# LayerNorm centred by one matmul and copied out by ScalarE, with all engine orders written anew

## The chip, the cores and the metric

The kernel runs on the eight cores of one Trainium2 chip, one launch, each core on one element of the batch; no core speaks to another. A core has TensorE (PE, with its weight loads shown as PEld), VectorE (DVE), ScalarE (ACT), GpSimd (POOL) and SyncE (SP), which here only issues DMAs. The metric is the device time of the slowest core, in microseconds.

## The reference, cut to what matters

Per core x is 512 tokens of 128 channels. All layers of the stack are computed.

```
xn = layernorm(x)                       # no gain, no bias
s  = causal_attention(xn) @ out_w + out_b        # one head of 128
h  = xn
for layer in range(6):
    t = shift(h)                        # half the channels come from the token before
    q, k, v = split(t @ Wqkv[layer])    # 16 heads of 64
    q, k = rotary(l2norm(q) * q_scale), rotary(l2norm(k) * k_scale)
    o = softmax(8 * q @ k.T, window of 32 and the window before) @ v
    h = o @ Wo[layer] + h
    u = shift(h)
    c = u - mean(u)                     # the centred values: what the change makes otherwise
    n = c / sqrt(mean(c * c) + 1e-5) * ln_g + ln_b
    a, gate = split(n @ W1 + b1)        # 2 x 341
    h = (a * gelu(gate)) @ W2 + b2 + h
out = x + s * silu(h)
```

## The kernel before

Activations lie with the channels on the 128 partitions for the products and with tokens on the partitions for attention. A layer is cut into 4 tiles of 128 tokens, so 6 layers make 24 tile steps, numbered n = 0 to 23. Tile n + 4 is the same tokens in the next layer, and its input is the output of tile n. The work of a tile is spread over a software pipeline of five stages: projection of q, k and v, with squares on ScalarE and rotary products on VectorE (`project`, `square`, `rope`); norms, transposes of q and k, and scores (`sums_of_squares`, `norms`, `join`, `normalise`, `transpose_qk`, `scores`); softmax (`maxima`, `subtract`, `exponentials`, `sums`, `probabilities`); values, output projection and LayerNorm (`values`, `attend`, `residual`, `mean`, `variance`, `standardise`, `affine`); and the feed-forward part (`hidden`, `gelu`, `gated_values`, `ffn_out`, `layer_output`), whose output is the next layer's input (`input_low`, `input_high`).

A slot s holds one stage each of five neighbouring tiles. Slots run from 5 to 24: slot 5 is `filling(s)`, slots 6 to 23 are `steady(s)`, slot 24 is `draining(s)`, which also holds the single-head causal attention (`causal_*`) for the 4 tiles. Each engine has its own three lists of calls, written out by hand; an engine works through its list in order and waits on semaphores for what others make. There is no other order. A call with an index that names no tile does nothing.

PSUM holds `pj` and `sc` for projections and scores, and 4 banks (`ring`) for all else. `BANK` says which banks a kind of job uses in turn, and `JOBS` the order of the jobs, from which a job's wait for the bank's previous user follows (`job`, `released`).

The LayerNorm of tile n goes through these steps: `residual` (VectorE, lines 1291 and 1292) makes ls; `mean(n)` (PE) multiplies ls by `avg`, all of whose elements are 1/128, so that each element of the bank is the mean; `centre` (VectorE, line 1301) writes lc = ls - mean to SBUF; `centred_squares` (ScalarE, line 918) squares lc; `variance` (PE) averages the squares; `variances` (VectorE, line 1247), `deviations` (GpSimd, line 622), `spread` (PE, line 1819), `standardise` (VectorE, line 1309) and `affine` (line 1320) make the input of `hidden`.

The values of attention need V of a window and of the window before. `values_copy(n, r)` (ScalarE, line 799) brings half r of V from PSUM to `v_sb`, and `duplicate_values(n, r)` (SP, lines 503 to 507) copies it from there into the doubled `v` by four DMAs (three for the first tile of a layer). It waits for that copy and for the values of tile n - 1; `values(n, 0)` on PE waits for both halves of tile n. `load_pieces(s, c)` on the same queue loads a quarter of the next layer's weights (`wst`, line 466; `wo_sb`, `wf_sb`, scales), and `next_weights_high` (ScalarE, line 784) makes the high part `w_hi` of them. SP's list in the steady part before:

```
load_pieces(s - 7, 0)
duplicate_values(s - 8, 1)
load_pieces(s - 7, 1)
load_pieces(s - 7, 2)
duplicate_values(s - 7, 0)
load_pieces(s - 7, 3)
```

In its draining list, `duplicate_values(n, 1)` stands ahead of `duplicate_values(n, 0)` for the tiles 17 to 20 and 22.

Of the kernel before, what the change touches and what calls it, by code (L numbers as in the profile page):

```python
# [72 lines left out]
def weight_chunks(s):  # L73
# [9 lines left out]
BANK = {"Q": (3, 0,),  # L83
        "K": (3, 2,),
        "PT": (0, 1,),
        "V": (1, 2,),
# [4 lines left out]
        "A_QKV": (2,),  # L91
        "A_SCORES": (0,),
        "A_PT": (1,),
        "A_MIX": (0,),
        "A_OUT": (1,),
        "MEAN": (1,),
        "VAR": (1,),
        "SPREAD": (3,),
        "ATTN": (1,)}

JOBS = []
for s in SLOTS:
    if s < FIRST + 1:
        JOBS += [("Q", s - 5, 0),
                 ("Q", s - 5, 1),
                 ("K", s - 5, 0),
# [18 lines left out]
                 ("K", s - 3, 1),  # L125
                 ("VAR", s - 5, 0),
                 ("SPREAD", s - 5, 0),
                 ("PT", s - 4, 0),
# [4 lines left out]
                 ("PT", s - 4, 1),  # L133
                 ("OUT", s - 5, 0),
                 ("V", s - 3, 0),
                 ("ATTN", s - 4, 0),
                 ("V", s - 3, 1),
                 ("Q", s - 2, 0),
                 ("MEAN", s - 4, 0),
                 ("Q", s - 2, 1),  # L140
                 ("K", s - 2, 0),
                 ("VAR", s - 4, 0),
                 ("K", s - 2, 1),
                 ("SPREAD", s - 4, 0)]
    elif s < LAST:
        JOBS += [("A_SCORES", s - 14, 0),
                 ("A_QKV", s - 6, 0),
                 ("A_PT", s - 3, 0),
                 ("GATE", s - 5, 0),
                 ("PT", s - 4, 0),  # L150
                 ("A_OUT", s - 5, 0),
                 ("PT", s - 4, 1),
                 ("U", s - 4, 0),
                 ("U", s - 4, 1),
                 ("VALUE", s - 5, 0),
                 ("V", s - 3, 0),
                 ("A_MIX", s - 13, 0),
                 ("OUT", s - 5, 0),
                 ("ATTN", s - 4, 0),
                 ("V", s - 3, 1),  # L160
                 ("Q", s - 2, 0),
                 ("MEAN", s - 4, 0),
# [5 lines left out]
    else:  # L168
        JOBS += [("A_QKV", s - 1, 0),
                 ("GATE", s - 5, 0),  # L170
                 ("PT", s - 4, 0),
                 ("VALUE", s - 5, 0),
                 ("PT", s - 4, 1),
# [4 lines left out]
                 ("A_QKV", s, 0),  # L178
                 ("ATTN", s - 4, 0),
                 ("Q", s - 2, 0),  # L180
                 ("Q", s - 2, 1),
                 ("MEAN", s - 4, 0),
                 ("V", s - 3, 1),
                 ("K", s - 2, 0),
                 ("VAR", s - 4, 0),
                 ("A_SCORES", s - 1, 0),
                 ("K", s - 2, 1),
                 ("SPREAD", s - 4, 0),
                 ("PT", s - 3, 0),
                 ("GATE", s - 4, 0),  # L190
                 ("PT", s - 3, 1),
                 ("VALUE", s - 4, 0),
                 ("U", s - 3, 0),
                 ("U", s - 3, 1),
                 ("V", s - 2, 0),
                 ("A_PT", s - 1, 0),
                 ("OUT", s - 4, 0),
                 ("ATTN", s - 3, 0),
                 ("A_MIX", s - 1, 0),
                 ("Q", s - 1, 0),  # L200
                 ("V", s - 2, 1),
                 ("MEAN", s - 3, 0),
                 ("Q", s - 1, 1),
                 ("K", s - 1, 0),
                 ("VAR", s - 3, 0),
                 ("K", s - 1, 1),
                 ("A_SCORES", s, 0),
                 ("A_OUT", s - 1, 0),
                 ("SPREAD", s - 3, 0),
                 ("A_QKV", s + 1, 0),  # L210
                 ("PT", s - 2, 0),
                 ("GATE", s - 3, 0),
                 ("PT", s - 2, 1),
                 ("VALUE", s - 3, 0),
                 ("V", s - 1, 0),
                 ("U", s - 2, 0),
                 ("U", s - 2, 1),
                 ("A_PT", s, 0),
                 ("OUT", s - 3, 0),
# [3 lines left out]
                 ("MEAN", s - 2, 0),  # L223
                 ("A_MIX", s, 0),
                 ("VAR", s - 2, 0),
                 ("A_QKV", s + 2, 0),
                 ("A_OUT", s, 0),
                 ("SPREAD", s - 2, 0),
                 ("GATE", s - 2, 0),
                 ("PT", s - 1, 0),  # L230
                 ("PT", s - 1, 1),
# [45 lines left out]
def build(nc, x, wqkv, wo, wf, qsc, tabs, masks, eyes, eyes_b, aw, out):  # L277
    with ExitStack() as ctx:  # L278
# [180 lines left out]
        def _(sp):  # L459
# [99 lines left out]
            def filling(s):  # L559
                pass  # L560
# [611 lines left out]
        def _(dve):  # L1172
# [121 lines left out]
            def centre(n):  # L1294
                if not valid(n):
                    return
# [942 lines left out]
```

## Time and profile before

| what | value |
|---|---|
| runs, us | 476.74, 478.64, 478.44; median 478.44 |
| the profiled execution, us | 477.79 |
| its slowest core (6), first to last instruction, us | 475.9 |
| busy on it: PE, VectorE, ScalarE, GpSimd | 88%, 82%, 71%, 68% |
| mean granted clock of TensorE on it | 0.970 |

All readings are of core 6 unless another core is named. Times in rows count from its first instruction. In a row of the timeline, "[0.49 <-DVE xs L1341]" means that the engine stood idle for 0.49 us before it and that the end of line 1341 on VectorE released it. Matmuls of one kind in a row are shown as one row with their count, and the ends of pipelined matmuls are modelled. "SPq" is SyncE's own issuing, not the transfer; PE's granted clock is a share of full speed, 2.4 GHz, so that 0.50 is the lower of its levels, 1.2 GHz. VectorE's sum of squares at line 1219 opens a slot on VectorE, and slots are told by its start.

### The profile page before, as it was taken

How to read it: one execution, taken by the hardware profiler on the slowest of the kernel's cores; microseconds unless marked ns; L12 is line 12 of the kernel's file. 1: busy time of each engine (PE TensorE's matmuls, PEld its weight loads, DVE VectorE, ACT ScalarE, POOL GpSimd, SP SyncE). 2: the span in 40 equal slices, each digit the busy share in tenths (PEclk: the TensorE clock that was granted, in tenths of full speed). 3: DMA queues.
4: the chain of work that ended last, by engine and by line, in shares of the span. 5: the costliest groups of instructions: out<-in, count | busy, mean ns of one | idle time of the engine just before them, and what ended most of it. 6: DMA issues, size and time to landing. Idle time of an engine off the chain costs nothing. (4 is left out here: it accounts for less than half of the span.)

```text
span 475.9 us, 20196 instructions; the slowest of 8 cores (464.7 to 475.9 us)
## 1 busy us (share of the span) xinstructions
PE 420.6 (88%) x8374; PEld 358.5 (75%) x8374; DVE 390.6 (82%) x859; ACT 336.9 (71%) x631; POOL 322.7 (68%) x204
## 2 busy tenths in 40 slices
PE   4776789989999899989999999898979899999974
PEld 4364578878878787877878888786867778879764
DVE  3878679998999899999999999878769598895535
ACT  2355368787787698778779778847768386768764
POOL 3788748796787688679679777948558386557010
PEclk9998899999999999999999999979989799999999
DMA  5723142345224224324422422414133032021210
GB/s 159 184 56 88 28 112 61 100 103 119 77 70 124 69 75 110 86 56 110 117 72 65 125 65 69 129 42 98 37 89 80 13 93 56 17 69 48 68 25 22
DMA packets 32473, 37.89 MB, mean 80 GB/s; under 512 B 5376, under 2 KB 23168, under 8 KB 32384
## 3 DMA queue, kind: packets, MB, share of 16 engines
q1 hardware_dynamic: 32384, 36.62, 29.9%
q8 instruction: 67, 1.10, 1.0%
q14 instruction: 22, 0.18, 0.1%
HBM read 18.25 MB, written 0.26 MB: 39 GB/s over the span
## 5 line engine op out<-in xcount | busy, mean ns | idle before, releaser
L669 POOL TENSOR_TENSOR t<-t,norm_r 128x1024 f32<-128x1024 f32 x48 | 90.6, 1906 | 92.0 <-DVE norm_r L1190 91.4
L660 POOL TENSOR_TENSOR t<-t 128x1024 f32<-128x1024 f32 x48 | 114.0, 2375 | 2.5 <-DVE t L451 2.5
L794 ACT ACTIVATE sq<-pj 128x512 f32<-128x512 f32 x96 | 57.1, 596 | 45.0 <-PE pj L1674 40.1
L1674 PEld LDWEIGHTS ring<-pT,v 64*64 64x64 f32 x2304 | 54.0, 143 | 29.4 <-issue 19.1
L1207 DVE TENSOR_TENSOR t<-pj,rot 128x512 f32<-128x512 f32 x96 | 66.0, 687 | 10.8 <-ACT sq L794 5.9
L1674 PE MATMUL ring<-pT,v 64*64 64x32 f32 x2304 | 59.5, 228 | 16.8 <-DMA v<-v_sb 7.5
L451 DVE TENSOR_TENSOR t<-pj,rot 128x512 f32<-128x512 f32 x96 | 65.3, 681 | 0.0
L1674 PE MATMUL pj<-w_hi,xs_hi 128*128 128x512 f32 x96 | 47.3, 493 | 10.8 <-DVE t L451 9.2
L1707 PE MATMUL ring<-eye,t 128*128 128x128 f32 x384 | 56.2, 281 | 0.0
L1219 DVE TENSOR_REDUCE norm_v<-sq 128x32 f32<-128x2048 f32 x24 | 54.6, 2274 | 0.9 <-ACT sq L794 0.9
L1674 PE MATMUL ring<-pT,v_sb 64*64 64x32 f32 x768 | 52.9, 226 | 0.2 <-issue 0.2
L1674 PE MATMUL ring<-values_sb,wo_sb 128*128 128x128 f32 x384 | 50.6, 286 | 0.0
L1707 PEld LDWEIGHTS ring<-eye,t 128*128 128x128 f32 x384 | 47.3, 149 | 4.0 <-issue 0.8
L679 POOL TENSOR_TENSOR pn<-e,den 128x1024 f32<-128x1024 f32 x24 | 45.7, 1905 | 4.8 <-DVE den L1283 4.8
L1674 PE MATMUL sc<-kT,qT 64*32 64x64 f32 x3072 | 41.2, 224 | 8.7 <-issue 8.7
L799 ACT ACTIVATE v_sb<-ring 128x512 f32<-128x512 f32 x48 | 28.7, 597 | 28.3 <-PE ring L1674 28.2
L1674 PEld LDWEIGHTS ring<-values_sb,wo_sb 128*128 128x128 f32 x384 | 46.7, 198 | 2.2 <-issue 0.6
L1674 PEld LDWEIGHTS sc<-kT,qT 64*32 64x32 f32 x3072 | 35.7, 105 | 14.9 <-issue 14.1
L1674 PE MATMUL ring<-la,wf_sb 128*128 128x128 f32 (+1 forms) x288 | 43.9, 290 | 1.4 <-DVE la L1320 1.4
L1674 PEld LDWEIGHTS ring<-pT,v_sb 64*64 64x64 f32 x768 | 43.7, 144 | 1.1 <-issue 1.1
L622 POOL TENSOR_TENSOR dev_r<-dev_v,power 128x1 f32<-128x1 f32 (+1 forms) x25 | 14.3, 570 | 41.7 <-DVE dev_v L1247 32.1
L638 POOL TENSOR_TENSOR w_lo<-wst,w_hi 128x768 fp32r<-128x768 f32 x22 | 40.1, 1821 | 0.7 <-ACT w_hi L784 0.7
(122 smaller groups left out, 974.3 us busy)
## 6 DMA issues: line engine op xcount, KB each, us to landing
v<-v_sb SPq DMA_DIRECT2D x96, 128.0 KB, 2.4
wst<-wqkv_dram SPq DMA_DIRECT2D x66, 128.0 KB, 3.2
v<-v_sb SPq DMA_DIRECT2D x84, 64.0 KB, 2.1
wo_sb<-wo_dram SPq DMA_DIRECT2D x24, 128.0 KB, 3.0
wf_sb<-wf_dram SPq DMA_DIRECT2D x18, 134.5 KB, 2.6
wf_sb<-wf_dram SPq DMA_DIRECT2D x6, 134.0 KB, 3.6
qsc_sb<-qsc_dram SPq DMA_DIRECT2D x6, 128.0 KB, 4.2
v<-wqkv_dram SPq DMA_DIRECT2D x6, 128.0 KB, 3.9
```

The lines of the kernel that those rows point to most:

```text
L451: return engine.tensor_tensor(t2[:, g, h:h + 512].rearrange("p (h s d) -> p h s d", h=heads, s=2), src.rearrange("p (h s d) -> p h s d", h ...
L622: return nc.gpsimd.tensor_tensor(to, v, power[:].to_broadcast(list(v.shape)), ALU.pow)
L638: nc.gpsimd.tensor_tensor(w_lo[:, layer % 2, cols], staged(layer, c), w_hi[:, layer % 2, cols].bitcast(F32), ALU.subtract).then_inc(w_lo_r ...
L660: nc.gpsimd.tensor_tensor(v, v, t2[:, g, :], ALU.add).then_inc(joined.sem, 1)
L669: nc.gpsimd.tensor_tensor(v, v, norm_r[:, n % NORMS, g * H:g * H + H].unsqueeze(2).to_broadcast([P, H, D]), ALU.mult).then_inc(normed.sem, 1)
L679: nc.gpsimd.tensor_tensor(pn[:], e[:], den[:].unsqueeze(2).to_broadcast([P, H, 2 * W]), ALU.mult).then_inc(probs_ready.sem, 1)
L794: nc.scalar.activation(sq[:, c // 2, h:h + 512], pj[c % 2][:], ACT.Square).then_inc(squared.sem, 1)
L799: nc.scalar.activation(dst, src, ACT.Copy).then_inc(sig.sem, 1)
L1207: nc.vector.tensor_tensor(t1[:, n % 2, g, h:h + 512].rearrange("p (h d) -> p h d", h=heads), bank[:].rearrange("p (h d) -> p h d", h=heads ...
L1219: nc.vector.tensor_reduce(out=norm_v[:], in_=sq[:].rearrange("p g (h d) -> p (g h) d", h=H), op=ALU.add, axis=AX_X).then_inc(reduced.sem, 1)
L1674: return nc.tensor.matmul(to, lhsT, rhs, start=start, stop=stop, skip_group_check=True)
L1707: last = nc.tensor.transpose(bank[:, P * k:P * k + P], t1[:, n % 2, g, c:c + P], eye[:])
```

## The change

`cen`, the identity less `avg`, is made once by VectorE. `mean(n)` multiplies by `cen` in place of `avg`, so that the bank holds the centred values. `centre` is gone from VectorE. ScalarE squares the bank itself, and a new step `centred_out` copies the bank to lc, for which `standardise` now waits. `VAR` moves to the bank behind `MEAN`, bank 3. Banks and jobs get a new plan. All engines' lists are written anew.

In the steady part: PE has the mean ahead of the transposes of q, and the first two scores at the end of the slot rather than at the start of the next. VectorE loses `centre`; `affine` goes to the next slot's start. ScalarE's copy of V's first half goes from before the exponentials to behind `input_high`, `centred_squares` and `centred_out` go ahead of the query copies, and the weights' high part is made one slot earlier. SyncE gets one block of loads, then the second half of one tile and the first half of the next. The fill and the drain are other lists altogether; the cut below has what the prediction speaks of.

```diff
+            dve.wait_ge(s_norm, 16)
+            dve.wait_ge(s_avg, 1)
+            nc.vector.tensor_tensor(cen[:], eye[:], avg[:], ALU.subtract).then_inc(s_cen, 1)
...
-            def centre(n):
-                ...
-                nc.vector.tensor_tensor(lc[:], ls[:, P * (n % NT):P * (n % NT) + P], bank_of(("MEAN", n, 0))[:, 0:P], ALU.subtract).then_inc(centred.sem, 1)
             def standardise(n):
+                dve.wait_ge(centred.sem, centred.of(n, 1))
                 dve.wait_ge(ring_filled, filled(("SPREAD", n, 0)))
...
             # PE, mean(n)
-                mm(job("MEAN", n)[:, 0:P], avg[:], ls[:, P * (n % NT):P * (n % NT) + P]).then_inc(ring_filled, 1)
+                pe.wait_ge(s_cen, 1)
+                mm(job("MEAN", n)[:, 0:P], cen[:], ls[:, P * (n % NT):P * (n % NT) + P]).then_inc(ring_filled, 1)
...
             # ScalarE, centred_squares(n)
-                act.wait_ge(centred.sem, centred.of(n, 1))
-                nc.scalar.activation(lq[:], lc[:], ACT.Square).then_inc(lsq_ready.sem, 1)
+                act.wait_ge(ring_filled, filled(("MEAN", n, 0)))
+                nc.scalar.activation(lq[:], bank_of(("MEAN", n, 0))[:, 0:P], ACT.Square).then_inc(lsq_ready.sem, 1)
+            def centred_out(n):
+                if n:
+                    act.wait_ge(xhat_ready.sem, xhat_ready.of(n - 1, 1))
+                act.wait_ge(lsq_ready.sem, lsq_ready.of(n, 1))
+                act.wait_ge(ring_filled, filled(("MEAN", n, 0)))
+                nc.scalar.activation(lc[:], bank_of(("MEAN", n, 0))[:, 0:P], ACT.Copy).then_inc(centred.sem, 1)
...
             # SP, steady(s)
-                load_pieces(s - 7, 0)
-                duplicate_values(s - 8, 1)
-                load_pieces(s - 7, 1)
-                load_pieces(s - 7, 2)
-                duplicate_values(s - 7, 0)
-                load_pieces(s - 7, 3)
+                load_pieces(s - 5, 0)
+                load_pieces(s - 5, 1)
+                load_pieces(s - 5, 2)
+                load_pieces(s - 5, 3)
+                duplicate_values(s - 6, 1)
+                duplicate_values(s - 5, 0)
...
             # SP, draining(s), where s = 24 (before: "duplicate_values(s - 7, 1)" ahead of "(s - 7, 0)", and so on)
+                duplicate_values(s - 6, 1)
+                duplicate_values(s - 5, 0)
+                load_pieces(s - 5, 1)
+                duplicate_values(s - 5, 1)
+                load_pieces(s - 5, 3)
+                duplicate_values(s - 4, 0)
+                load_pieces(s - 4, 1)
+                load_pieces(s - 4, 3)
+                duplicate_values(s - 4, 1)
...
             # VectorE, filling(s), where s = 5
-                maxima(s - 4)
                 subtract(s - 4)
                 rope(s - 2, 0)
                 rope(s - 2, 1)
+                sums(s - 4)
+                reciprocals(s - 4)
                 residual(s - 5)
-                sums(s - 4)
-                centre(s - 5)
-                reciprocals(s - 4)
                 sums_of_squares(s - 2)
...
             # PE, draining(s): scores(s - 1, 3) ahead of causal_project(s + 1) and transpose_p(s - 2, 0)
                 scores(s - 1, 2)
+                scores(s - 1, 3)
                 causal_project(s + 1)
                 transpose_p(s - 2, 0)
-                hidden(s - 3, "GATE")
                 transpose_p(s - 2, 1)
-                scores(s - 1, 3)
...
             # VectorE, draining(s)
+                maxima(s - 1)
+                subtract(s - 1)
                 causal_add(s - 1)
-                maxima(s - 1)
                 gated_values(s - 3, 0)
...
             # ScalarE, draining(s)
+                exponentials(s - 1)
                 values_copy(s - 1, 0)
+                causal_pT(s)
                 values_out(s - 2, 0)
                 values_out(s - 2, 1)
-                causal_pT(s)
-                exponentials(s - 1)
```

## Rows read from the trace of the kernel before

**Rows 1.** Span and mean granted clock of the two slowest cores.

```profile
core 4: 473.3 us, clock 0.960
...
core 6: 475.9 us, clock 0.970
```

**Rows 2.** Stretches, core 6: length; busy PE, PEld, DVE, ACT, POOL; clock; DMA; GB/s.

```profile
84.20:304.58 220.38, 207.30 (x4489) 179.55 (x4482) 203.80 (x443) 177.01 (x326) 173.25 (x105) 1.00 0.35 92
254.55:271.12 16.57, 15.79 (x370) 13.74 (x358) 15.68 (x36) 13.60 (x26) 13.35 (x9) 1.00 0.34 92
365.19:386.86 21.67, 18.71 (x369) 16.41 (x357) 15.66 (x36) 13.63 (x26) 13.30 (x9) 0.84 0.22 54
...
352.00:354.00 2.00, 2.00 (x28) 1.25 (x31) 1.68 (x8) 0.46 (x1) 0.00 (x0) 0.50 0.04 8
```

**Rows 3.** Waits of core 6 from 84.20 to 304.58: us, times, longest.

```profile
DVE xs L1341 <- PE ring L1674: 4.7, 10, 1.3
...
DVE mx L1254 <- PE sc L1674: 2.3, 4, 0.8
```

**Rows 4.** Instructions by line, core 6: busy us, mean ns | idle before.

```profile
L918 ACT ACTIVATE lq<-lc 128x128 f32<-128x128 f32 x24 | 7.5, 311 | 1.5 <-DVE lc L1301 0.9 <-PE ring L1674 0.3
...
L1301 DVE TENSOR_TENSOR lc<-ls,ring 128x128 f32<-128x128 f32 x24 | 6.9, 288 | 4.2 <-PE ring L1674 2.5
...
L960 ACT ACTIVATE a_o<-ring 128x128 f32<-128x128 f32 x4 | 1.1, 263 | 0.6 <-PE ring L1674 0.6
```

**Rows 5.** ScalarE's timeline, core 6, clean slot and drain: start, us, instruction.

```profile
255.67 0.83 ACT L784 ACTIVATE w_hi<-wst 128x768 fp32r<-128x768 f32 x1
...
257.15 1.07 ACT L799 ACTIVATE pT<-ring 128x512 f32<-128x512 f32 x2
...
263.43 0.31 ACT L899 ACTIVATE xs_hi<-xs 128x128 fp32r<-128x128 f32 x1 [0.49 <-DVE xs L1341]
...
447.44 1.06 ACT L856 ACTIVATE e<-e 128x1024 f32<-128x1024 f32 x1
...
449.11 0.60 ACT L799 ACTIVATE v_sb<-ring 128x512 f32<-128x512 f32 x1
```

**Rows 6.** SyncE's issuing, core 6, clean slot, tile 18 and the last tile.

```profile
261.89 0.54 SPq L503 DMA_DIRECT2D v<-v_sb  x1
...
264.39 0.58 SPq L487 DMA_DIRECT2D wf_sb<-wf_dram  x1
...
271.21 0.44 SPq L466 DMA_DIRECT2D wst<-wqkv_dram  x1
...
346.46 1.23 SPq L507 DMA_DIRECT2D v<-v_sb  x2
...
450.94 1.23 SPq L507 DMA_DIRECT2D v<-v_sb  x2
```

**Rows 7.** The copies of V at line 507, core 6, from issue to landing.

```profile
DMA to landing us min/median/max: 2.3/2.4/3.6
```

**Rows 8.** PE's timeline, core 6: two products of values behind a wait.

```profile
350.55 0.32 PE L1674 MATMUL ring<-pT,v 64*64 64x32 f32 x8 [2.89 <-DMA v<-v_sb]
...
455.94 0.32 PE L1674 MATMUL ring<-pT,v 64*64 64x32 f32 x8 [1.04 <-DMA v<-v_sb]
```

**Rows 9.** Waits from 300 to 400, core 3 (first) and core 6.

```profile
PE ring L1674 <- DMA v<-v_sb: 3.0, 1, 3.0
...
PE ring L1674 <- DMA v<-v_sb: 5.8, 2, 2.9
```

**Rows 10.** VectorE's timeline, core 6, fill.

```profile
61.80 0.28 DVE L1291 TENSOR_TENSOR ls<-ring,xs 64x128 f32<-64x128 f32 x1 [2.94 <-PE ring L1674]
...
64.06 2.23 DVE L1219 TENSOR_REDUCE norm_v<-sq 128x32 f32<-128x2048 f32 x1
...
84.20 2.28 DVE L1219 TENSOR_REDUCE norm_v<-sq 128x32 f32<-128x2048 f32 x1
```

**Rows 11.** VectorE's timeline, core 6, drain.

```profile
441.18 1.23 DVE L1254 TENSOR_REDUCE mx<-sc 128x16 f32<-128x1024 f32 x1 [3.25 <-PE sc L1674]
```

More of the change, by code:

```diff
@@ new lines, in filling @@
+                next_weights_high(s - 2)
+                warm_exp(s - 5)
+                values_copy(s - 3, 1)
+                input_high(s - 1)
+                values_out(s - 4, 0)
+                exponentials(s - 3)
+                values_out(s - 4, 1)
+                queries(s - 2, 0)
+                square(s - 1, 0)
+                square(s - 1, 1)
+                centred_squares(s - 4)
+                keys(s - 2, 0)
+                centred_out(s - 4)
+                queries(s - 2, 1)
@@ new lines, in filling, with steady @@
+                square(s - 1, 2)
+                keys(s - 2, 1)
+                square(s - 1, 3)
+            def steady(s):
+                warm_gelu(s - 5)
+                next_weights_high(s - 2)
+                gelu(s - 5, 0)
+                causal_exp(s - 4)
+                first_weights_high(s - 3, 1)
+                gelu(s - 5, 1)
+                gelu(s - 5, 2)
+                probabilities_out(s - 4, 0)
+                probabilities_out(s - 4, 1)
+                first_weights_high(s - 3, 3)
+                warm_exp(s - 4)
+                first_weights_high(s + 6, 2)
+                exponentials(s - 3)
+                values_out(s - 4, 0)
+                values_out(s - 4, 1)
+                input_high(s - 1)
+                causal_pT(s - 12)
+                first_high(s + 4)
+                values_copy(s - 3, 0)
+                square(s - 1, 0)
+                causal_mixed(s - 8)
+                values_copy(s - 3, 1)
+                square(s - 1, 1)
+                centred_squares(s - 4)
+                centred_out(s - 4)
+                queries(s - 2, 0)
+                queries(s - 2, 1)
+                square(s - 1, 2)
+                keys(s - 2, 0)
+                keys(s - 2, 1)
+                causal_qkv(s - 11)
+                square(s - 1, 3)
@@ L1018, in filling, with draining @@
+            def draining(s):
+                warm_gelu(s - 5)
+                causal_qkv(s - 1)
                 probabilities_out(s - 4, 0)
@@ L1450, in filling @@
                 rope(s - 4, 2)
-                rope(s - 4, 3)
                 sums_of_squares(s - 4)
-                maxima(s - 5)
-                subtract(s - 5)
                 norms(s - 4, 0)
+                first_low(s - 3)
                 norms(s - 4, 1)
@@ L1505, in filling @@
                 gated_values(s - 5, 2)
-                rope(s - 2, 3)
+                maxima(s - 3)
+                subtract(s - 3)
                 layer_output(s - 5)
                 input_low(s - 1)
-                maxima(s - 3)
-                subtract(s - 3)
+                sums(s - 3)
+                residual(s - 4)
                 rope(s - 1, 0)
-                residual(s - 4)
-                sums(s - 3)
-                centre(s - 4)
                 rope(s - 1, 1)
@@ L1594, in draining @@
                 norms(s - 1, 2)
+                maxima(s - 2)
                 norms(s - 1, 3)
```

569 lines of the change are left out of this document (252 added, 317 removed).

## Prediction

> **What bounds the kernel now.** I read the spans of the cores first: core 6 ends last, 475.9 us after its first instruction, and the next core ends at 473.3, so an effect that only core 6 feels can save 2.6 at most [rows 1]. Then the stretches of core 6, cut where VectorE starts its sum of squares, which happens once in each slot. The 13 slots from 84.20 to 304.58 take 220.38 us, 16.95 each. The slot from 254.55 is a clean one: 16.57 us, in which PE works 15.79, VectorE 15.68, ScalarE 13.60 and GpSimd 13.35. Two engines are within 0.9 us of full, so nothing that shortens one of them alone is worth more than the other leaves. The slot from 365.19 takes 21.67 with the same work in it [rows 2].
>
> Next the waits of the 13 slots: VectorE waits 4.7 us for PE's last feed-forward product and 2.3 us for the scores [rows 3], that is 7.0 / 13 = 0.54 a slot. VectorE's order alone would thus need about 16.95 - 0.54 = 16.4 us, and PE's chain as much: both are nearly the bound, and PE is where VectorE waits. What is far above 16.6 lies at the two ends: the fill, slots 17 to 20 of the tiles, and the drain.
>
> **The change, part by part.**
>
> *The centring.* Before, PE makes a mean, VectorE subtracts it (0.288 us a piece), and ScalarE squares the result (0.311). After, PE's one matmul has the same shape; VectorE loses its 0.288, ScalarE squares out of PSUM and gains one 128x128 copy. No row has that copy in this place; the nearest are the copy of the same size out of PSUM at line 960, 0.263, and the square itself, 0.311 [rows 4]. With 18 steady slots the bounds are: a gain of 18 x 0.288 = 5.2 if VectorE sets the pace, a loss of 18 x 0.311 = 5.6 if ScalarE does. ScalarE is idle 16.57 - 13.60 = 3.0 us in a clean slot [rows 2], and the copy stands ahead of the query copies, between squares that wait for PE's projections; so I hide it. If that cover is gone, it costs the 0.26 to 0.31 a slot. VectorE's gain is mostly eaten by PE, for which it already waits. I take -1 for the 18 slots. The new order of the banks (variance behind the copy in the same bank, for one) puts the copy's 0.26 ahead of the variance, which has the whole of projection 3 in PE's queue behind it; I cost it at nothing.
>
> *SyncE's queue, steady part.* It now loads the next layer's pieces first and then copies the halves of V: second half of tile n, then first half of n+1. In time this means first half of a tile, all loads, second half. And the first half comes later, because ScalarE now copies V's first half to SBUF after the high part of the layer input (263.43, 0.31) rather than before the exponentials. In the clean slot: V's copy ends about 263.74 + 0.60 = 264.34, where the copies to the doubled V began at 261.89 before. Four copies take 264.39 - 261.89 = 2.50 [rows 6], so until 266.84. Five loads of 0.44 to 0.58 [rows 6] with gaps of some 0.05 take 2.5 to 3.1, until 269.3 to 269.9. The last of the second half's four copies is issued about 1.9 later, 271.2 to 271.8, and lands 2.4 us (median) later, 3.6 at most [rows 7]: 273.6 to 274.2 by the median. It is wanted where the first transposed probabilities are out: 257.15 + 0.54 (half of the 1.07 for two) in this slot [rows 5], a slot of 16.57 later at 274.26. The slack is 0.1 to 0.7, where it was about 3. A landing of 3.6 would be up to 1.1 late, and all four engines stand behind these products of values (PE's in-order queue has the projections behind them). In most slots I take no wait; in the four that load a layer's scales as well I take 0.5 us each, +2 (bounds for those: 0 and 1.2 each). The weights that come first in the queue are no problem: the split into a high part is wanted at 255.67 + 16.57 = 272.24 [rows 5], and the loads are issued by 269.9 and come ahead of the copies.
>
> Steady part together: -1 + 2 = +1, with bounds -5.2 and +5.6 + 18 x 0.8 = +20.
>
> *SyncE's queue, first draining part.* Before, in the slots of tiles 17 to 20, the second half's copies stand ahead of the first half's, so the first half, ready long before, is copied last: the copies issued from 346.46 [rows 6] hold the values until 350.55, after a wait of 2.89 [rows 8]. From 300 to 400 such waits cost core 6 5.8 us, core 3 3.0 [rows 9]. After the wait PE's granted clock is 0.50 in 352 to 354 [rows 2], the lower of its two levels, and the slot from 365.19 took 5.1 more than the clean one. After the change the halves go in their natural order through tile 21. What the order costs is at least core 3's 3.0 and at most, on core 6, the 5.8 with the low clock behind it, some 8. Because the slowest core is then another, I take -5.
>
> *The fill.* PE, VectorE and ScalarE get new lists. VectorE's `residual(0)` waits 2.94 us at 61.80 for PE's attention output, and all behind it, the sums of tile 3 at 64.06 included, waits too; the next sums come 20.14 us later, at 84.20, 3.57 over a clean slot [rows 10]. After, `maxima(1)`, `subtract(1)` and `sums(1)` stand ahead of that residual, and the attention output comes earlier in PE's list, ahead of projections of tile 3. Bounds: 0 (PE is as late as before, only the wait moves) and 2.94 + 3.57 = 6.5. I take -3.5, near the one wait of 2.94.
>
> *The drain.* The maxima of the last tile wait 3.25 us at 441.18, since its scores stand behind causal work in PE's queue [rows 11]; its exponentials start at 447.44 [rows 5], 5.03 after the maxima's end, though one subtraction of some 1.2 is all that must lie between: the rest is gating, copies and a table load. After the change the four scores run together, maxima and subtraction follow directly, and the exponentials precede V's copy. That is up to 3.25 + 3.8 = 7.1 for the probabilities. But the values of the last tile wait not for them but for V: 455.94, after 1.04 on the copies [rows 8], whose last ones leave from 450.94 [rows 6] after ScalarE's copy of V at 449.11 [rows 5]. That copy comes only as much earlier as ScalarE's shorter list in front of it, 2 to 3. Bounds 0 and 7.1; I take -3, near the limit that the copies set. One causal step now between two gelus at the very end costs up to 0.5, and centring without a stop on VectorE gives about 0.3 back: nothing together.
>
> *The sum.* The profiled execution took 477.79 (span 475.9). 477.79 - 3.5 + 1 - 5 - 3 = 467.3. It lies 0.65 below the median of the runs, 478.44, so the forecast is 468.
>
> **Rivals.** Half a per cent, 2.4 us, is about what a measurement here can tell from no change.
>
> 1. *The second half of V lands late in most slots.* If contention adds 0.6 us in the 14 or so loaded slots, +8: 476, no change. For it: slack of 0.1 to 0.7 by the sum above, landings up to 3.6. Against: the median of 2.4.
> 2. *The other side: the low clock in every loaded slot.* The place is the same, the second half's copies behind the loads. If they leave after about 271.9 of that slot (274.26 less 2.4) by 2 us and more, PE stands idle as it did for 2.89 at 350.55, and runs the next part at the lower level. Such a slot took 21.67 against 16.57, +5.1; 14 of them: 468 + 14 x 5.1 = 539; by a wait of 2.9 alone, with no loss of clock, 509. Against: a wait of 2 us needs the loads to take nearly twice their time. The Trainium skill's page "TensorE: Matmul & The Clock Gate", section "HAM oscillation — how this bites in real kernels", says that a wait for DMA between bursts of matmuls lets the clock fall, and that each following burst then starts cold, in every turn of a loop. By that rule the waits would repeat the price each slot; the trace agrees for the slots at 350 (0.50 after 2.89) and shows none in the clean ones (1.00).
> 3. *ScalarE's copy is not hidden:* 18 x 0.31 = +5.6: 473.5.
> 4. *VectorE alone was the bound:* 5 more gained: 463.
> 5. *Fill and drain give nothing:* the waits only change places: 468 + 6.5 = 474.5.
>
> **How the numbers follow.** Chances: the forecast (462 to 473) 0.50; rival 1 0.17; rival 2 0.07; rival 3 0.10; rival 4 0.08; rival 5 0.08. Faster than 476.05: 0.49 of the forecast, 0.08 of each of the rivals 1, 3 and 4, 0.06 of rival 5, together 0.79. Within half a per cent: 0.01, 0.05 of rival 1 and 0.02 each of the rivals 3 and 5, 0.10. Slower: 0.04 of rival 1 and 0.07 of rival 2, 0.11. The range, 459 to 477, leaves out rival 2, the worse part of rival 1 and gains beyond rival 4.
>
> **What would show it.** Slots from the seventh on of 16.5 to 17.0 us, with VectorE's waits for PE grown by about its 0.29 a slot: the steady part is right. The waits of values for V's copies: under 0.5 us in most slots, more in those that load scales; a row of them in each slot speaks for rivals 1 and 2, and the granted clock decides between these. Tiles 17 to 20 in 17 to 18 us each with the clock at full: the queue's order was the cause. For the fill: the sums of squares of tile 4 near 81 instead of 84.20. For the drain: the last maxima without their 3.25, and the last values waiting for V's copies for longer than 1.04, since only the copies hold them. A wait of VectorE's `standardise` for ScalarE's copy, or squares that start later after their projections, would speak for rival 3. The forecast is wrong if slots grow to over 17.5 with PE waiting for DMA, or if a new wait on a bank stops PE.

## The result, and the profile after

The changed kernel takes 488.22 us in the median of its runs (484.41 to 493.40), the kernel before 478.54. The ratio is 1.0208, with a 95% interval from 1.0142 to 1.0273: slower by 1.4 to 2.7 per cent, where 468 had been forecast. In some executions cores of one die run at a lower granted clock, as 4 and 5 did in the profiled one after (0.907 and 0.908), so medians here are of all runs, ratios of the undisturbed ones alone, the readings of the other cores, and the stage times means of the cores 0 to 3. This is the list of the cores, kernel after:

```profile
core 0: 483.8 us, clock 0.957
...
core 3: 472.2 us, clock 0.978
core 4: 491.6 us, clock 0.907
core 5: 484.5 us, clock 0.908
...
core 7: 468.9 us, clock 0.983
```

I cut each execution at VectorE's sums of squares, one for each tile (line 1219 before, 1229 after): the fill ends with the sums of tile 4, the steady part of 13 slots with those of tile 17, the next four slots with those of tile 21; the drain runs from the sums of tile 23 to the end. Differences of these starts, mean of the cores 0 to 3, in us; the last column is PE's waits of values for V's copies between 86 and 306:

| kernel | fill | steady | tiles 17 to 20 | drain | waits for V |
|---|---|---|---|---|---|
| before | 85.7 | 220.8 | 73.0 | 53.4 | 0.6 |
| after | 84.2 | 235.2 | 70.0 | 54.7 | 10.1 |

Nearly all of it is in one place. The fill gives 1.5, tiles 17 to 20 give 3.0 (5.0 in the mean of all eight cores, 74.2 to 69.2), the drain costs 1.3, and the 13 steady slots cost 14.4. The stretches of core 0, kernel after (columns as in [rows 2]):

```profile
84.43:324.41 239.98, 214.97 (x4466) 186.72 (x4462) 201.51 (x430) 177.74 (x339) 173.27 (x106) 0.96 0.33 83
159.15:182.61 23.46, 18.51 (x365) 16.12 (x355) 15.54 (x34) 13.62 (x27) 13.29 (x9) 0.85 0.42 77
...
166.00:168.00 2.00, 1.34 (x33) 1.31 (x34) 0.00 (x0) 0.61 (x1) 0.00 (x0) 0.50 0.00 0
168.00:171.00 3.00, 3.00 (x29) 2.25 (x28) 1.52 (x7) 0.00 (x0) 0.00 (x0) 0.50 0.02 5
```

The 13 slots take 239.98, against 220.38 on core 6 before, and do the same work; VectorE's busy time is even lower (201.51 against 203.80, as the centring left it). One slot takes 23.46. In PE's timeline, core 7 first and then core 0, the products of values stand behind a wait for V's copies:

```profile
159.33 0.32 PE L1673 MATMUL ring<-pT,v 64*64 64x32 f32 x8 [1.63 <-DMA v<-v_sb]
...
166.66 0.44 PE L1673 MATMUL ring<-pT,v 64*64 64x32 f32 x8 [4.84 <-DMA v<-v_sb]
```

After the wait of 4.84 us, PE's clock is at 0.50, its lower level, for 166 to 171. The Trainium skill's page "TensorE: Matmul & The Clock Gate", section "HAM oscillation — how this bites in real kernels", says that a wait for DMA between bursts of matmuls lets the clock fall and that the next burst starts cold; the trace agrees, 0.50 in the rows above, but not in every turn of the loop.

Waits of core 0 from 86 to 306, kernel after:

```profile
ACT values_sb L841 <- PE ring L1673: 17.8, 11, 6.5
...
PE ring L1673 <- DMA v<-v_sb: 12.1, 6, 4.8
...
DVE xs L1343 <- PE ring L1673: 11.5, 11, 2.5
```

Six waits for V make 12.1 us. ScalarE then waits for the values, and VectorE for the feed-forward product (11.5 us, where [rows 3] has 4.7 on core 6): the end of the chain, not its cause.

Why V is late is read in ScalarE's timeline and SyncE's queue. ScalarE, core 7, a slot without a wait: high part of the input, copy of V's first half, then the transposed probabilities that open the values:

```profile
200.41 0.31 ACT L891 ACTIVATE xs_hi<-xs 128x128 fp32r<-128x128 f32 x1 [0.49 <-DVE xs L1343]
200.63 0.58 ACT L791 ACTIVATE v_sb<-ring 128x512 f32<-128x512 f32 x1
...
210.76 0.59 ACT L791 ACTIVATE pT<-ring 128x512 f32<-128x512 f32 x1
```

SyncE's issuing, core 7, in the same slot:

```profile
201.23 0.54 SPq L503 DMA_DIRECT2D v<-v_sb  x1
...
203.73 0.99 SPq L466 DMA_DIRECT2D wst<-wqkv_dram  x2
...
206.24 0.54 SPq L503 DMA_DIRECT2D v<-v_sb  x1
...
207.44 1.21 SPq L507 DMA_DIRECT2D v<-v_sb  x2
```

The copies start when ScalarE's copy ends, 201.21. They take until 203.7, five loads until 206.2, and the last copy of the second half is issued at 207.44 + 0.60 = 208.04. With the median landing of 2.4 it is there at 210.4, and wanted at 210.76 + 0.59 = 211.35: the slack is 0.9 us. In the clean slot before, the last copy was issued at 268.5 and wanted at 274.26: slack 3.3.

This is the forecast's own measure, with the landing as a median. The trace's semaphore events tell when the copies of these two slots landed: after, at 211.5, 3.5 us behind the last issue, and PE began the products of values at 212.25; before, on core 6, at 272.0, and PE began them at 274.93. What was left in fact is 0.7 us, where it had been 2.9. A landing of 3.5 us was among the long ones before; in the changed kernel it is the rule. On the cores 0 to 3, from 84 to 306, the second half of V lands in the median 3.6 us after its last issue after the change (49 tiles, half of them between 3.1 and 4.2, the longest 7.9). Before, it took 2.4 (54 tiles, a quarter of them 3.4 or more, the longest 4.6), and the first half takes 2.4 in both kernels.

### The profile page after: what moved, and what is told of

The parts are those of the page before. It is cut to its first block, busy times and chain, and to the rows that moved or that the text cites. A ratio compares the mean times of both kernels' runs of the same rounds, so it can differ in the third digit from the quotient of the medians.

```text
span 491.6 us, 20223 instructions; the slowest of 8 cores (468.9 to 491.6 us)
## 1 busy us (share of the span) xinstructions
PE 442.1 (90%) x8374; PEld 377.6 (77%) x8374; DVE 387.0 (79%) x836; ACT 342.1 (70%) x655; POOL 322.3 (66%) x204
## 4 chain that ended last, share of the span: by engine, by line
PE 69%; issue 6%; DVE 5%; DMA 5%; ACT 5%; SPq 5%; POOL 5%; ACTq 0%; DVEq 0%; POOLq 0%
PE ring L1673 41%; PE pj L1673 13%; PE ring L1706 7%; PE sc L1673 6%; DMA v<-v_sb 4%; PE ring L1747 2%; POOL t L661 2%; POOL t L652 1%; DVE norm_v L1229 1%; SPq L507 1%; SPq L504 1%; SPq L503 1%; ACT gate L860 1%; ACT w_hi L776 1%; ACT pT L791 1%
## 5 line engine op out<-in xcount | busy, mean ns | idle before, releaser
L1673 PEld LDWEIGHTS ring<-pT,v 64*64 64x64 f32 x2304 | 57.1, 151 | 28.9 <-issue 18.8
L1673 PE MATMUL ring<-pT,v 64*64 64x32 f32 x2304 | 62.4, 235 | 14.1 <-DMA v<-v_sb 10.3
L1673 PE MATMUL ring<-pT,v_sb 64*64 64x32 f32 x768 | 55.1, 233 | 0.5 <-issue 0.5
L1229 DVE TENSOR_REDUCE norm_v<-sq 128x32 f32<-128x2048 f32 x24 | 54.6, 2277 | 0.8 <-ACT sq L786 0.8
L1673 PEld LDWEIGHTS ring<-values_sb,wo_sb 128*128 128x128 f32 x384 | 48.6, 205 | 3.3 <-ACT values_sb L841 1.6
L1673 PE MATMUL sc<-kT,qT 64*32 64x64 f32 x3072 | 43.3, 233 | 5.3 <-issue 5.3
L1673 PE MATMUL ring<-la,wf_sb 128*128 128x128 f32 (+1 forms) x288 | 46.4, 302 | 1.6 <-issue 1.1
L1673 PEld LDWEIGHTS ring<-pT,v_sb 64*64 64x64 f32 x768 | 45.5, 152 | 0.0
L841 ACT ACTIVATE values_sb<-ring 128x512 f32<-128x512 f32 x48 | 26.2, 594 | 27.5 <-PE ring L1673 27.4
L1673 PE MATMUL pj<-w_lo,xs_hi 128*128 128x512 f32 x96 | 41.3, 430 | 0.0
L1673 PE MATMUL pj<-w_hi,xs_lo 128*128 128x512 f32 x96 | 41.2, 429 | 0.0
```

Source lines behind the costliest of these rows:

```text
L841: nc.scalar.activation(values_sb[:, 4 * j:4 * j + 4, :], quad(job), ACT.Copy).then_inc(values_ready.sem, 1)
L1229: nc.vector.tensor_reduce(out=norm_v[:], in_=sq[:].rearrange("p g (h d) -> p (g h) d", h=H), op=ALU.add, axis=AX_X).then_inc(reduced.sem, 1)
L1673: return nc.tensor.matmul(to, lhsT, rhs, start=start, stop=stop, skip_group_check=True)
```

## The experiments

Kernels were run in five groups, each group on one chip: e1 to e4; e5 to e8; e9, e10, e2b and e4_again; e11 to e14; e15 and e16. Ratios are to the kernel before in the same group, with 95% intervals.

**V's first half copied early.** Changed kernel, ScalarE's steady list, one line moved back to where it was before:

```diff
                 first_weights_high(s + 6, 2)
+                values_copy(s - 3, 0)
                 exponentials(s - 3)
...
                 first_high(s + 4)
-                values_copy(s - 3, 0)
```

> The changed kernel, with ScalarE's steady copy of V's first half back ahead of the exponentials, so that SyncE's whole chain can start some 2.4 us earlier; all else as changed. Theory A: most of the waits for V go, 472 to 480. If instead the loads in front of the second half, not the late start, decide, the waits stay in the slots that load scales and it is 480 to 485. Theory B: 484 or more.

Measured: 475.69 us, 0.9861 (0.9762 to 0.9959). The same kernel in another group:

> The changed kernel with V's first half copied early, once more, for an interval: 0.98 to 0.99 of before.

Measured: 475.52, 0.9914 (0.987 to 0.9958). Of the loss of the steady part 11.8 of 14.4 us is gone in the first profile (223.4) and 9.2 in the second (226.1). The second half of V lands after 2.6 and 2.5 us in the median in these two, behind the same loads. Of the waits on core 0 in the first profile one is left, 3.0 us in the first steady slot:

```profile
PE ring L1673 <- DMA v<-v_sb: 3.0, 1, 3.0
```

So one line of ScalarE's list turns the change from 2% slower into 1% faster. A place in between gives back a part of the slack:

```diff
                 exponentials(s - 3)
+                values_copy(s - 3, 0)
                 values_out(s - 4, 0)
...
-                values_copy(s - 3, 0)
```

> The changed kernel with ScalarE's copy of V's first half behind the exponentials and ahead of the copies of the values and the layer input: about 1 us later than in the early place, 2.5 us earlier than in the changed kernel. If the slack of V decides, one microsecond of it can be missed: the steady part as with the early copy, 222 to 226, and 472 to 478. If the copy has to be ahead of the exponentials for another reason: over 230 and 480.

Measured: 476.62, 1.0005 (0.997 to 1.004); steady 225.8, waits for V 3.0. Steady part and time lie in the range of the first case, at its upper end. The time is about one per cent behind that of the earliest place, and the intervals of this and of e14 do not meet; but the profile of e14 has the same steady part and waits (226.1 and 3.3), so where that per cent goes is not shown.

**The order of SyncE's queue.** Changed kernel, steady list as before the change:

```diff
                 load_pieces(s - 5, 0)
+                duplicate_values(s - 6, 1)
                 load_pieces(s - 5, 1)
                 load_pieces(s - 5, 2)
+                duplicate_values(s - 5, 0)
                 load_pieces(s - 5, 3)
-                duplicate_values(s - 6, 1)
-                duplicate_values(s - 5, 0)
```

> The changed kernel, with SyncE's steady list back in the old order (load, second half of V, two loads, first half, load); all else as changed. Theory A (the second half of V waits in the queue behind five loads and lands late, and PE then runs at the lower clock): the waits of values for V fall from 13.9 us on core 0 to under 4 and the time falls from about 487 to 470 to 478. Theory B (the copy on ScalarE, or the new lists of PE and VectorE, cost the time): it stays at 483 or more.

Measured: 546.06, 1.1241 (1.1027 to 1.1455). Both cases missed. The waits of values are gone; but the last loads now stand behind the late first half of V, while the changed kernel wants the weights' high part one slot earlier. Waits of core 0, over its whole span:

```profile
ACT w_hi L776 <- DMA wst<-wqkv_dram: 51.5, 18, 4.7
```

The same with V's first half early (the diffs of e1 and e2 together):

> The changed kernel with V's first half copied early and SyncE's steady list in the old order, the weights' high part still made early. If the new order of the queue is needed for the early weights alone: ScalarE waits for weights as in the first experiment, some 0.3 to 2 us a slot, 478 to 500. If the early copy frees enough of the queue: 470 to 475, no worse than the early copy alone.

Measured: 510.01, 1.065 (1.0585 to 1.0716), 15.8 us of waits for weights on core 3 from 86 to 306, none for V. The early weights need the new order of the queue. And with the high part a slot later, V still late:

```diff
# e1's edit, and ScalarE's steady list:
-                next_weights_high(s - 2)
+                next_weights_high(s - 3)
# and next_weights_high(s - 2) left out at the end of the fill
```

> The changed kernel, with SyncE's steady list in the old order as in the first experiment, and the weights' high part made one slot later again, as before the change, so that it does not starve. V's first half is still copied late. If the place of the second half behind the loads is what costs: 470 to 479, waits of values under 4 us. If the late copy leaves the queue too little time in any order: 484 or more, with waits for V or for weights.

Measured: 492.59, 1.0278 (1.0254 to 1.0303). The waits for V fall to 3.4, yet the middle one of the 13 slots takes 17.9 on every core, and all of them 237.8 in the mean. GpSimd, whose list has the low part ahead of the joins, now waits for the high part. Core 3 from 86 to 306:

```profile
POOL w_lo L630 <- ACT w_hi L776: 22.2, 12, 1.9
```

So this run doesn't judge the place of the second half by itself: the wait moved to another engine.

**What makes V land late: traffic, or the issue.** The scales' load moved behind the copies:

```diff
                 duplicate_values(s - 6, 1)
                 duplicate_values(s - 5, 0)
+                load_scales(s - 5)
# the load of the scales is left out of load_pieces(s, 3)
```

> The changed kernel, with only the load of a layer's scales (four in all) moved in SyncE's queue from ahead of the second half of V to behind the first half of the next tile. If the copies land late because they queue up behind that traffic: the waits of values of 2 us and more in the first half of the kernel go, those of 1 to 2 us stay, and the time falls by 4 to 10 from about 487. If the late start of the chain alone decides: within 3 us of the changed kernel.

Measured: 497.70, 1.0232 (1.0092 to 1.0372), steady 239.8, waits 9.7: no gain. On the cores 0 to 3 the waits are as large as before the move, and some moved with the load: on core 1 a wait of 4.46 stands at 184.41, one slot behind the place where the changed kernel has 5.74 at 166.47. Thin loads, which bring 32 columns of each piece from layer 2 on and leave the rest of these weights as an earlier layer had it:

```diff
-                sp.dma_start(staged(layer, c)[:, to], wqkv[layer, :, first:first + 256]).then_inc(stage_of(layer, c)[0], 16)
+                thin = 32 if layer >= 2 else 256
+                to = slice(256 * third, 256 * third + thin)
+                sp.dma_start(staged(layer, c)[:, to], wqkv[layer, :, first:first + thin]).then_inc(stage_of(layer, c)[0], 16)
# load_output and load_ffn: 32 columns from layer 2 on
```

> The changed kernel, its orders untouched, but for the layers 2 to 5 each load of weights brings 32 columns in place of all of its piece (the rest of these weights is left as an earlier layer had it; the scales are loaded in full): as many loads are issued, with about an eighth of the bytes. If the traffic of the loads ahead of it makes the second half of V land late: the waits of values in the second to fifth layer go and it takes 472 to 479. If the late issue alone (ScalarE's late copy, then five issues in the queue) does it: within 3 us of the changed kernel, about 487.

Measured: 491.44, 1.0235 (1.0211 to 1.026), steady 230.7 (233.9 in the mean of all eight cores, against 236.4 in the changed kernel), waits 8.6. The time is no better and the waits are nearly as long, so the bytes of the weights alone are not it. All scales loaded ahead of the fill:

```diff
-        qsc_sb, rot = sb("qsc_sb", [P, 2, 4, D]), sb("rot", [P, 2, 2, NT, 2, D])
+        qsc_sb, rot = sb("qsc_sb", [P, DEPTH, 4, D]), sb("rot", [P, 2, 2, NT, 2, D])
...
+            for layer in range(2, DEPTH):
+                load_rotary(layer)
             def filling(s):
# a semaphore for each layer, and no load of scales in load_pieces
```

> The changed kernel with the scales of all six layers loaded ahead of the fill into buffers of their own, so that no load of scales stands in the steady queue; V's first half is still copied late. The waits for V in the changed kernel stand in the slots of that load and the ones behind them, and moving the load by one place moved the waits with it. If the load of scales is what tips them: waits of values from 86 to 306 under 3 us in place of 10, and 472 to 478. If any late landing does it: 483 or more.

Measured: 482.97, 1.0134 (1.0057 to 1.021), steady 231.7, waits 7.2: between the two cases. Both together:

> The changed kernel, its orders untouched and V's first half copied late, with both sources of traffic taken out of the steady queue: the loads of weights of the layers 2 to 5 bring 32 columns each (the rest is left as an earlier layer had it) and all scales are loaded ahead of the fill. With the thin loads alone the steady part was 233.9 us in the mean of the cores, with the scales ahead 229.8, in the changed kernel 236.4. If the traffic of both is what makes V late: 222 to 225, waits of values under 3 us, 472 to 477. If the late start and the issues of the queue do it: 229 or more, 480 and up.

Measured: 480.48, 1.0051 (0.9997 to 1.0104), steady 230.3, waits 6.7. Without either traffic a third of the steady loss of these profiles goes (4.9 of 14.4), where the early copy takes 9.2 to 11.8. By the times the share is larger: the ratio falls from 1.0208 to 1.0051, which is about half of the way to 0.9914 or 0.9861. So the late start counts beside the traffic, and how the loss divides between them is not settled. The second half of V still lands after 3.3 us in the median here. What makes V late with little traffic is in part in SyncE's issuing of this kernel, core 0, around a wait in the steady part and one behind it:

```profile
240.75 0.59 SPq L508 DMA_DIRECT2D v<-v_sb  x1
241.39 3.77 SPq L511 DMA_DIRECT2D v<-v_sb  x2
...
344.53 0.43 SPq L468 DMA_DIRECT2D wst<-wqkv_dram  x1
345.00 2.12 SPq L477 DMA_DIRECT2D wo_sb<-wo_dram  x1
...
348.43 1.23 SPq L511 DMA_DIRECT2D v<-v_sb  x2
```

and PE's timeline there:

```profile
247.12 0.32 PE L1677 MATMUL ring<-pT,v 64*64 64x32 f32 x8 [2.60 <-DMA v<-v_sb]
...
352.91 0.31 PE L1677 MATMUL ring<-pT,v 64*64 64x32 f32 x7 [2.37 <-DMA v<-v_sb]
```

An issue that takes 0.43 to 0.62 us as a rule now and then takes 2 or 3 (a pair 3.77 in place of 1.23). Each of this core's three waits from 86 to 306 follows such an issue, the first together with one more load. With 3 us of slack this costs nothing; with 0.7 it is a wait of PE. Such issues are not new: on core 0 before, a load at 273.00 took 2.13 to issue.

In the changed kernel itself the landing counts for more than the issue. The cores 0 to 3 have 18 waits for V in the steady part. Eight of them stand behind an issue, in the chain from V's first half on, that took about 0.9 us or more over its usual length; they make 14 of the 40 us. Behind the other ten all issues were about as usual, and the copies landed 3.2 to 7.9 us after the last one. The longest wait on core 0 is such a case: the last copy ahead of the wait at 166.66 was issued at about 159.4, and PE's product began 7.2 us later, with the DMA engines 90 to 95% busy from 160 to 164.

**The centring alone, in the old orders.** Kernel before, with `cen`, ScalarE's square out of PSUM and `centred_out` right behind it, and `centre` left out; all else as before:

```diff
-                mm(job("MEAN", n)[:, 0:P], avg[:], ls[:, ...])
+                mm(job("MEAN", n)[:, 0:P], cen[:], ls[:, ...])
...
                 centred_squares(s - 4)
+                centred_out(s - 4)
...
-                centre(s - 4)
```

> The kernel before, with the centring alone changed: one matmul with identity less 1/128, ScalarE squares out of PSUM and copies out, no subtraction on VectorE; orders, banks and queues as before. Theory A: within 3 us of before (475 to 482). Theory B: slower by 0.3 us a slot or more, 484 and up.

Measured: 489.07, 1.0143 (1.0043 to 1.0244), steady 229.3 against 220.8. So the new centring costs time in the old orders. The loss is 0.65 us a slot, more than twice the copy's own 0.28, so it is not the copy's time alone. The waits of core 1 from 86 to 306 suggest that the LayerNorm chain ends later:

```profile
DVE mx L1271 <- PE sc L1680: 6.1, 6, 1.8
...
PEld ring L1680 <- ACT lq L918: 4.6, 11, 0.4
POOL dev_r L622 <- DVE dev_v L1264: 4.2, 12, 0.4
```

On the same core before, these were 2.4, 1.7 and 1.7.

**The centring back on VectorE, in the new orders** (with the early copy):

```diff
                 residual(s - 4)
                 rope(s - 1, 0)
+                centre(s - 4)
# mean with avg, square out of SBUF, no centred_out
```

> The changed kernel with V's first half copied early (which by itself gave 475.7 us, 0.986 of before) and with the centring back as it was: mean by PE, subtraction on VectorE, square out of SBUF, no copy on ScalarE. If the copy on ScalarE costs about what it cost in the old order (the ratio was 1.014, some 7 us): 467 to 471, 0.97 to 0.975 of before. If the new order hides the copy, as the forecast had it: 473 to 478.

Measured: 479.50, 1.0004 (0.9944 to 1.0063). Fill 86.4, steady 225.9 and drain 55.2; the two profiles with the new centring (e2, e14) have 83.6 and 85.0, 223.4 and 226.1, 54.7 and 54.6. Both cases of the expectation are missed, as the time lies above them. Taking ScalarE's copy away and giving VectorE its subtraction back gains nothing: the new centring is level or about one per cent better, as the intervals of this and of e14 just overlap. The run changes both engines at once, so it does not show the copy to be free by itself.

**Natural order of V's halves alone.** Kernel before, draining list, for tiles 17 to 20:

```diff
-                duplicate_values(s - 7, 1)
+                duplicate_values(s - 7, 0)
...
-                duplicate_values(s - 7, 0)
+                duplicate_values(s - 7, 1)
```

> The kernel before, with SyncE's draining list alone changed: first half of V ahead of the second for tiles 17 to 20. If the late first half was what made slots 17 to 20 long: 3 to 8 us faster, 470 to 475. If the DMA traffic of those slots makes the wait whatever the order: no change, 477 to 480.

Measured: 475.60; tiles 17 to 20 take 68.1. The same kernel in another group:

> The kernel before with the halves of V in their natural order for tiles 17 to 20, once more, for an interval: 0.98 to 0.99 of before, as the first three rounds and the profile had it (tiles 17 to 20 in 68 in place of 74 us).

Measured: 0.9833 (0.981 to 0.9857), tiles 17 to 20 in 68.3, steady 222.2, and no wait for V on core 0. This part of the change is worth 4.7 us in the mean of the cores 0 to 3 (about 6 in that of all), and more on the slowest.

**The fill.** On top of the early copy:

```diff
                 rope(s - 3, 2)
-                maxima(s - 4)
...
                 rope(s - 3, 3)
+                maxima(s - 4)
                 subtract(s - 4)
```

> The changed kernel with V's first half copied early, and in the fill the maxima of tile 1 moved behind the norms of tile 2, so that their wait of 2.6 us for the scores holds no norms. If that wait is what takes back the fill's gain: the sums of tile 4 start 1.5 to 3 us earlier, and the kernel takes 472 to 474. If PE with its lower clock holds the fill: no change, 474 to 478.

Measured: 476.52, 0.9953 (0.9895 to 1.0011), fill 83.7 against 83.6 in e2: no change, the second case. VectorE's wait wasn't what held the fill.

**Put together.**

> The changed kernel with V's first half copied early, the centring back on VectorE, and the scales' load behind the copies of V. Theory (the late V and the copy on ScalarE are what the change lost, the queue's order in slots 17 to 20 what it won): 465 to 470. If one of them is made up by the other's slack: 472 to 476.

Measured: 480.08, 1.0 (0.9951 to 1.0048). The edits are those of e2, e5 and e6. Both cases missed: like e5 it is level with the kernel before. With the centring back on VectorE the gain of the early copy does not show.

The edits of e2 and e11 together, the centring as changed:

> The changed kernel with V's first half copied early and with all scales loaded ahead of the fill. The one wait of 2 to 3 us for V that the early copy left (first steady slot) should go: 470 to 474, 0.98 to 0.985 of before. If that wait has another cause or the fill pays for the loads: 474 to 478.

Measured: 471.91, 0.9843 (0.9785 to 0.9901), waits for V 1.1: the best version of the changed kernel.

The edits of e4 and e11 together, on the kernel before:

> The kernel before with the halves of V in natural order for tiles 17 to 20 (0.983) and with all scales loaded ahead of the fill. Its steady part has slack of some 3 us for V, so the load of scales should cost it nothing: the same as without, 0.98 to 0.985.

Measured: 471.88, 0.9855 (0.9798 to 0.9911). Both kernels end level; the kernel before with four pairs of lines swapped (e4_again) does as well.

## Why the prediction was wrong

**SyncE's queue, steady part: the step that failed.** "In most slots I take no wait; in the four that load a layer's scales as well I take 0.5 us each, +2." The working up to the last issue held: V's late copy, four copies, five loads, then the second half. The term that failed is the landing of the second half, and with it the price of so small a slack. I set it at 2.4, the median of [rows 7], and at 3.6 at most. That row is of the old queue, and on core 6 the trace tells it for the first halves alone. In the new queue the second half landed after 3.6 in the median and 7.9 at worst, and now and then an issue was 0.9 to 1.6 us longer than usual (up to 2.5 in e15). That the slot read above still has 0.7 to spare, the upper end of the 0.1 to 0.7 forecast, is luck, two errors that cancel: the landing took 1.1 longer, and PE took V up 0.9 later than the end of the first transposed probabilities, when I had it wanted.

The place of the waits was half right. On the cores 0 to 3 the eight waits behind the first two loads of scales (issued at 81.5 and 156.64 on core 0) make 25.2 of the 40.3 us; they took 1.4 to 5.7 each where I had 0.5. Behind the third load there is no wait, behind the fourth one of about 1 us on three of these cores, and nearly all the rest stands in slots without scales, where I had none. A long wait also costs more than itself, since the clock falls behind it: 10.1 us of waits stand against 14.4 of loss. In place of +2 for this queue, the early copy alone gives back 9.2 to 11.8 of these 14.4. Why the landing grows stays open: it is 3.3 with most of the bytes gone (e15), and 2.5 to 2.6 behind the same loads when the chain starts earlier (e2, e14).

**The rivals.** Rivals 1 and 2 had this place and got 0.24 together. The truth lay between them: not 0.6 in each of 14 slots, nor the low clock in every slot, but 4.5 waits a core (mean of four) of about 2.2 us, and the clock's fall behind the long ones. Rival 3, the copy not hidden, was not borne out in the new order (e5); in the old one the new centring did cost (e3). Rival 4 did not come: VectorE has 2 us less to do in the steady part and the slots are no shorter for it. Rival 5 came true in the sum: the fill gave 1.5 and the drain cost 1.3.

**Tiles 17 to 20** were forecast at -5, and were -3.0 on the cores 0 to 3 and -5.0 on all; e4 shows the cause, as the forecast had it.

**The fill:** forecast -3.5, measured -1.5, which is not far from the scatter of the cores 0 to 3 (83.1 to 87.3 before, 82.8 to 85.6 after). VectorE's timeline, core 3 after, and the stretch before it:

```profile
49.19 1.23 DVE L1264 TENSOR_REDUCE mx<-sc 128x16 f32<-128x1024 f32 x1 [2.62 <-PE sc L1673]
```

```profile
45.00:50.00 5.00, 3.18 (x141) 2.74 (x126) 2.38 (x6) 0.84 (x1) 3.77 (x3) 0.52 0.10 30
```

The sums of tile 2 come at 41.58 on this core (45.67 before), 4.1 earlier; then PE stands idle for a third of the stretch, its clock is 0.52, and the scores are late. Of the 4.1 there is 1.25 left at tile 3 and 0.24 at tile 4. The lower bound that I gave, "PE is as late as before, only the wait moves", was nearly the case, and e7 shows that the place of VectorE's wait doesn't matter. That PE's low clock is what held the fill is argued from these rows, not shown by a run.

**The drain:** forecast -3, measured +1.3. Core 7 after, whose last sums of squares start at 414.23 (422.51 on core 6 before): VectorE, then GpSimd, then PE:

```profile
432.28 1.23 DVE L1264 TENSOR_REDUCE mx<-sc 128x16 f32<-128x1024 f32 x1 [1.95 <-PE sc L1673]
...
437.83 1.22 DVE L1286 TENSOR_REDUCE den<-e 128x16 f32<-128x1024 f32 x1 [1.27 <-ACT e L848]
...
439.42 1.90 POOL L671 TENSOR_TENSOR pn<-e,den 128x1024 f32<-128x1024 f32 x1 [8.46 <-DVE den L1293]
...
446.73 0.60 PE L1747 MATMUL ring<-eye,pn 128*128 128x128 f32 x4
...
449.22 0.27 PE L1673 MATMUL ring<-pT,v 64*64 64x32 f32 x5
```

The sums of the softmax come 23.6 after the last sums of squares, where they came 449.86 - 422.51 = 27.35 after them: 3.75 earlier, about half of the 7.1 that the forecast gave as its bound, as the maxima still wait 1.95 for the scores. But the values come 34.99 after, against 455.94 - 422.51 = 33.43 [rows 8]: 1.6 later. GpSimd's probabilities are ready at 441.32, and PE transposes their second half only at 446.73, since its list has LayerNorm, feed-forward and causal work in between. I had V's copies as the limit after the softmax, and ScalarE's copy ahead of them 2 to 3 earlier; the limit was PE's own order, and no wait for V is left there on this core. The copy did not come earlier either: ScalarE's last copy of V starts at 443.11, 28.88 after the last sums of squares, where it came 26.60 after them before (449.11 [rows 5]).

**The centring,** forecast -1 in the steady part with the copy hidden: in the place that the new order gives it, no cost of the new centring shows (e5). The copy takes 0.278 us, within the bounds of [rows 4]; the square out of PSUM takes 0.273, against 0.311 out of SBUF.

## What to carry to other kernels

When a change takes slack from a transfer, price the slack against the slowest issue and the most loaded landing that the trace shows, and allow for a landing that grows when the copies stand behind other loads, as here from 2.4 to 3.6 in the median: one late landing can stop PE and take its clock with it. A copy that frees a DMA belongs early in its engine's list, ahead of work that nobody waits for sooner. A queue's order, the slot in which its loads are used and the copies in it belong together: the old queue put back alone (e1) or with the early copy (e2b) was far slower, and with the later high part (e10) no faster.

## What the runs showed of the hardware

- A DMA issue on SyncE that takes 0.43 to 0.62 us as a rule takes 2 us and more now and then: 2.12 for a load, 3.77 for a pair of copies that takes 1.23 (e15, core 0), 2.13 for a load in the kernel before (core 0). What sets off such an issue stays open.
- The same four copies landed 2.4 us after the last issue in the median in the old queue, and 3.6 in the new one, right behind five loads (cores 0 to 3). With the DMA engines 90 to 95% busy it was 7 us once (core 0, issued at 159.4).
- What stays open too: why the waits prefer some slots of a layer. They do so on all cores, with and without the scales' load; and how the loss divides between the late start, the traffic and the long issues, since no run took out the long issues and e15 left the landing at 3.3 us.
